# Expert tiles of 16, 8 and 4 sequences instead of 16 and 8, a rewritten router, and the last three stages in one block

## The chip, the cores and the metric

The kernel runs on one core of one Trainium2 chip, as one launch. The metric is the device time of that launch in microseconds; lower is better. The engines named below are TensorE (PE; its weight loads are PEld), VectorE (DVE), ScalarE (ACT), GpSimd (POOL) and SyncE (SP), whose queue issues all the DMAs.

## The reference, cut to what matters

```python
x = x + _L0_xattn_ref(_layernorm(x), ctx_1024, Wq, Wkv)     # x: 128 sequences x 32 rows x 256
x = x + _L0_attn_ref(_layernorm(x), Wq, Wk, Wv)             # retention: a decayed sum over t, times Q
x = x + _L0_ffn_ref(_layernorm(x), W1, b1, W2, b2, Wa, Wb)

def _L0_ffn_ref(x, W1, b1, W2, b2, Wa, Wb):
    pooled = x.mean(axis=1)
    h = jnp.tanh(pooled @ W1 + b1)
    probs = jax.nn.softmax(h @ W2 + b2, axis=-1)             # 8 experts
    top_p, top_i = jax.lax.top_k(probs, 3)
    top_w = top_p / top_p.sum(axis=-1, keepdims=True)
    w = jnp.einsum('bk,bke->be', top_w, jax.nn.one_hot(top_i, 8))
    zone_outputs = 0
    for e in range(8):                                       # Wa[e]: 256x1024, Wb[e]: 1024x256
        z = jax.nn.gelu(x @ Wa[e]) @ Wb[e]
        zone_outputs = zone_outputs + z * w[:, e, None, None]
    return x + zone_outputs
```

Each of the 128 sequences goes to three experts, so there are 384 jobs of 32 rows each.

## The kernel before

The program has four blocks in a row, each of which all engines leave together: attention (L99 to about L530), `middle` (retention, the norm ahead of the experts, the router), `experts` and `finish`.

**Router (end of `middle`, L862 to L947).** From the logits DVE works out, in a chain in which each instruction waits for the one ahead of it, which three experts a sequence takes, its place among the sequences of the same expert, and from that a slot. The jobs of an expert are put into slots, and the slots into tiles that belong to one expert: 23 big tiles of 16 slots (512 columns) and then 9 middle tiles of 8 (256 columns), 32 tiles and 440 slots in all, whatever the data; slots that no job takes work on a column range of zeros (PAD). The table `plan` says for each slot which columns it reads and which expert its tile has; `slot_w` holds the weights of the jobs.

**Experts.** TensorE multiplies in a format that keeps only the upper part of a float (fp32r). So each operand is split into a part `hi` and a rest `lo`, and each product takes three matmuls (hi·hi, hi·lo, lo·hi). For a tile `t`, with `fc` counting eight pieces of 128 hidden columns:

- SP loads the 2 MB of weights of the tile's expert in four parts of 512 KB into `raw_a` and `raw_b`, as soon as the part of the tile before has been split (L1042).
- POOL gathers the tile's columns out of `xnT` into `cols` (L1071), one copy per slot, and writes the rests of the weights (`low_part`, L1020): all four for a big tile, three for a middle one.
- ACT writes the upper parts of the weights and columns (L1094, L1088) between its GELUs. It computes each GELU twice (L1103 into `h_hi`, L1104 in place).
- DVE writes the rest of each hidden piece (`h_lo`, L1133), the rest of the columns (`x_lo`, L1149), and adds the finished tile before, slot by slot, to `acc` (L1114, in five pieces at fc = 2 to 6). For middle tiles it also splits the fourth part of the weights: its upper part at fc = 6 (L1015), its rest after `h_lo` of fc = 7 (L1020). At the start of every tile it loads the slot addresses of the tile before out of `plan` into registers (L1028).
- PE runs `up(t, fc)` (L1168, 6 matmuls) and `down(t, fc-2)` (L1181, 6 matmuls) alternately. At fc = 0 and 1 of a tile the last two `down` of the tile before stand between, so `down(t, 0)` comes after `up(t, 2)`.

The tiles run in hardware loops of two tiles a turn, with some of them written out where the size changes. Ahead of the experts, SP copies `xnT` into `acc` (L695, two DMAs of 2 MB, issued as soon as the last rows are in `xnT`); then come the plan, the end of the block and the loads of the first tile.

**Finish (L1197).** PE turns `acc` back into rows, DVE adds the rows held in `out` and SP stores them.

## Time and profile before

| | us |
|---|---|
| median of 3 runs | 993.06 (992.65 to 993.29) |
| the profiled execution | 992.3 |
| its span | 990.6 |
| PE busy | 907.9 (92%) |
| PE weight loads busy | 748.6 (76%) |
| DVE busy | 555.4 (56%) |
| ACT busy | 567.8 (57%) |
| POOL busy | 474.9 (48%) |

By time, attention ends at about 278 us, `middle` with its router at about 336, the first expert matmul starts at 347.64, the first matmul with 256 columns at 850.87, and PE starts to turn `acc` back at 974.05. The busy time of PE counts a matmul until its modelled end, so that neighbouring matmuls overlap in the list: how fast they follow each other is read from the starts of rows in a row, not from their durations.

### The profile page before, as it was taken

The page shows a single profiled execution, that of the slowest core. Times are in us where ns is not written, and L with a number is a line of the kernel's source. Part 1 is how long each engine was busy: PE and PEld are TensorE (multiplying, and loading weights), DVE is VectorE, ACT ScalarE, POOL GpSimd, SP SyncE. Part 2 cuts the span into 40 slices and gives each one's busy share as a digit, 9 for nine tenths or more (in the row PEclk, how much of TensorE's full clock was granted, in tenths as well). Part 3 has the DMA queues.
Part 4 walks back from the last instruction along what each step waited for, and adds up shares of the span by engine and source line. Part 5 has one row for each costly group of instructions (what it writes and reads, how often), then busy time and mean ns, then how long its engine had stood idle before and what let it go on. Part 6 is the DMA issues. An engine that isn't in the chain of part 4 may idle for free. (4 is left out here: it accounts for less than half of the span.)

```text
span 990.6 us, 20700 instructions
## 1 busy us (share of the span) xinstructions
PE 907.9 (92%) x5754; PEld 748.6 (76%) x5754; DVE 555.4 (56%) x1440; ACT 567.8 (57%) x1074; POOL 474.9 (48%) x765
## 2 busy tenths in 40 slices
PE   6799999999937299999999999999999999998895
PEld 4578777887614178888888888888888888888885
DVE  1466666666666634555555445555554555666665
ACT  4366655665418266666666556666655566566650
POOL 3122222222155075555666565566665656577740
PEclk9999999999958589999999999999999999999998
DMA  8755444554013843222333322223333222454556
GB/s 281 243 157 173 150 143 146 166 162 149 1 65 107 263 141 106 86 85 85 93 109 97 112 97 85 85 85 106 106 100 109 87 85 88 127 166 156 167 179 224
DMA packets 83336, 128.07 MB, mean 129 GB/s; under 512 B 3810, under 2 KB 58210, under 8 KB 83042
## 3 DMA queue, kind: packets, MB, share of 16 engines
q1 hardware_dynamic: 83298, 127.61, 40.5%
q8 instruction: 17, 0.28, 0.1%
q14 instruction: 21, 0.17, 0.1%
HBM read 115.02 MB, written 8.39 MB: 125 GB/s over the span
## 5 line engine op out<-in xcount | busy, mean ns | idle before, releaser
L1133 DVE TENSOR_TENSOR h_lo<-pair,h_hi 128x512 fp32r<-128x512 f32 (+1 forms) x256 | 153.0, 611 | 285.2 <-ACT pair L1104 151.7
L1103 ACT ACTIVATE h_hi<-pair 128x512 fp32r<-128x512 f32 (+1 forms) x256 | 137.6, 537 | 235.9 <-PE pair L1168 235.9
L1020 POOL TENSOR_TENSOR wa_lo<-raw_a,wa_hi 128x1024 fp32r<-128x1024 f32 x62 | 149.9, 2417 | 158.8 <-ACT wa_hi L1094 158.8
L1168 PE MATMUL pair<-x_hi,wa_hi 128*128 128x512 f32 (+1 forms) x512 | 185.2, 362 | 11.6 <-DVE x_lo L1149 11.6
L1181 PE MATMUL pair<-h_hi,wb_hi 128*128 128x512 f32 (+1 forms) x512 | 185.9, 363 | 10.8 <-DVE h_lo L1133 10.8
L1168 PE MATMUL pair<-x_lo,wa_hi 128*128 128x512 f32 (+1 forms) x512 | 184.9, 361 | 0.0
L1168 PE MATMUL pair<-x_hi,wa_lo 128*128 128x512 f32 (+1 forms) x512 | 184.8, 361 | 0.0
L1181 PE MATMUL pair<-h_lo,wb_hi 128*128 128x512 f32 (+1 forms) x512 | 184.0, 359 | 0.0
L1181 PE MATMUL pair<-h_hi,wb_lo 128*128 128x512 f32 (+1 forms) x512 | 183.9, 359 | 0.0
L1020 POOL TENSOR_TENSOR wb_lo<-raw_b,wb_hi 128x1024 fp32r<-128x1024 f32 x55 | 144.5, 2644 | 18.3 <-ACT wb_hi L1094 18.3
L1104 ACT ACTIVATE pair<-pair 128x512 f32<-128x512 f32 (+1 forms) x256 | 136.5, 533 | 0.0
L1071 POOL COPY cols<-xnT 128x64 f32 x432 | 86.7, 256 | 84.6 <-issue 84.5
L1181 PEld LDWEIGHTS pair<-h_hi,wb_hi 128*128 128x128 f32 x512 | 96.6, 189 | 30.5 <-DVE h_lo L1133 12.6
L1168 PEld LDWEIGHTS pair<-x_hi,wa_hi 128*128 128x128 f32 x512 | 97.4, 190 | 26.9 <-issue 12.2
L1168 PEld LDWEIGHTS pair<-x_lo,wa_hi 128*128 128x128 f32 x512 | 97.4, 190 | 14.6
L1168 PEld LDWEIGHTS pair<-x_hi,wa_lo 128*128 128x128 f32 x512 | 97.3, 190 | 14.7
L1181 PEld LDWEIGHTS pair<-h_hi,wb_lo 128*128 128x128 f32 x512 | 96.7, 189 | 14.5
L1181 PEld LDWEIGHTS pair<-h_lo,wb_hi 128*128 128x128 f32 x512 | 96.7, 189 | 13.8
L1114 DVE SCALAR_TENSOR_TENSOR acc<-pair,slot_w,acc 128x64 f32 x440 | 97.0, 272 | 2.6 <-issue 2.6
L216 POOL TENSOR_SCALAR var_eps_b<-bn2b 128x1 f32<-128x1 f32 x32 | 7.1, 223 | 172.3 <-issue 87.5
L1149 DVE TENSOR_TENSOR x_lo<-cols,x_hi 128x1024 fp32r<-128x1024 f32 (+1 forms) x32 | 87.7, 2740 | 0.0
L62 PE MATMUL pair<-ident,acc 128*128 128x128 f32 x576 | 76.2, 279 | 5.8 <-PEq L1032 3.5
(206 smaller groups left out, 1198.3 us busy)
## 6 DMA issues: line engine op xcount, KB each, us to landing
acc<-in_ctx_dram SPq DMA_DIRECT2D x32, 1024.0 KB
raw_a<-in_L_ffn_Wa_dram SPq DMA_DIRECT2D x64, 512.0 KB, 3.4
raw_b<-in_L_ffn_Wb_dram SPq DMA_DIRECT2D x64, 512.0 KB, 3.9
x_all<-in_x_dram SPq DMA_DIRECT2D x8, 512.0 KB, 6.6
xnT<-in_ctx_dram SPq DMA_DIRECT2D x32, 128.0 KB
out_dram<-x_all SPq DMA_DIRECT2D x8, 512.0 KB, 3.0
acc<-xnT SPq DMA_DIRECT2D x2, 2048.0 KB, 11.7
x_rest<-out_dram SPq DMA_DIRECT2D x1, 1536.0 KB, 11.1
```

What stands on the lines that cost most here:

```text
L62: return pe.transpose(out, rows, identity)
L216: pool.tensor_scalar(var_eps[:, :], bn2[:, 1:2], EPS, None, ALU.add).then_inc(eps_added, 1)
L1020: eng.tensor_tensor(part_of(k, wa_s[q][1], wb_s[q][1]), part_of(k, raw_a, raw_b), part_of(k, wa_s[q][0], wb_s[q][0]).bitcast(F32), ALU.sub ...
L1071: last = pool.tensor_copy(cols[:, :, j * T:(j + 1) * T], m.xnT[:, :, ds(v[j], T)])
L1103: act.activation(h_s[fc % 4][0][:, 0:w], hidden, ACT.Gelu_apprx_tanh).then_inc(gelu_done[fc], 1)
L1104: act.activation(hidden, hidden, ACT.Gelu_apprx_tanh).then_inc(gelu_done[fc], 1)
L1114: last = dve.scalar_tensor_tensor(out=m.acc[:, :, ds(v[j], T)], in0=psZ_both[r][:, :, j * T:(j + 1) * T], scalar=m.slot_w[:, ds(slot_of(i, ...
L1133: dve.tensor_tensor(lo, psH[fc % 4][:, 0:w], hi.bitcast(F32), ALU.subtract).then_inc(h_lo[fc], 1)
L1149: dve.tensor_tensor(x_s[q][1][:, :, 0:w], cols[:, :, 0:w], x_s[q][0][:, :, 0:w].bitcast(F32), ALU.subtract).then_inc(x_lo, 1)
L1168: last = pe.matmul(psH[fc % 4][:, 0:w], wa_s[r][a][:, dc, fc * P:(fc + 1) * P], x_s[r][b][:, dc, 0:w], start=(n == 0), stop=(n == 2 * len( ...
L1181: last = pe.matmul(psZ[r][dc][:, 0:w], wb_s[r][a][:, fc, dc * P:(dc + 1) * P], h_s[fc % 4][b][:, 0:w], start=(fc == 0 and n == 0), stop=(f ...
```

## The change

Six things change together.

1. **Three tile sizes.** `ORDER` writes the tiles out: a small tile of 4 slots, six times (big, big, small), seven big, nine middle, one small. That is 19 big, 9 middle and 8 small tiles, 36 in all with 408 slots.
2. **Small tiles are not split.** Their weights go into buffers of their own (`own_a`, `own_b`) and their matmuls take plain fp32 operands: 4 matmuls instead of 12 per fc, with 128 columns. A GELU is computed once, and there is no `h_lo`. Where a small tile meets another size, PE runs `up` 0 and `up` 1 and then both late `down` of the tile before.
3. **The split of weights is cut and shared out anew.** The parts of `Wa` are now halves of its columns instead of halves of its rows; they are loaded and split in the order 0, 2, 1, 3. ACT writes all four upper parts (at fc = 3 to 6, after the columns at fc = 2); POOL writes the rests of three parts and DVE the rest of the fourth at fc = 7, for big and middle tiles alike. POOL gathers the columns of the tile after the next behind these. DVE adds the tile before in four pieces, each of which waits for the one ahead of it.
4. **The router is shorter.** It ranks the logits themselves, finds the three sizes with one scan, and writes first a plan of 20 slots for tiles 0 and 1 (`plan_first`), then the whole plan. The weights of the slots are worked out while tile 0 runs. ACT's tanh stands ahead of the norm of the last chunk.
5. **Order of DMAs.** SP loads the weights of tiles 0 and 1 ahead of the copy of `xnT` to `acc`, which comes next and ahead of the loads of tile 2.
6. **One block** for `middle`, `experts` and `finish`, and no loops in it. All stored rows come back into one buffer, which takes the place of a set of split weights.

The core of the diff:

```diff
+KINDS = "BMS"
+SIZE = dict(B=16, M=8, S=4)
+ORDER = "S" + "BBS" * 6 + "B" * 7 + "M" * 9 + "S"
...
+        for i in range(NCH - 1):
+            normalise(i)
...
+        act.activation(hid[:, :], psH, ACT.Tanh, bias=b1_sb[:, :]).then_inc(hid_ready, 1)
+        copy_turned(2 * NCH - 5)
+        normalise(NCH - 1)
...
+    def part_of(k, a, b):
+        return a[:, :, k * FF // 2:(k + 1) * FF // 2] if k < 2 else b[:, (k - 2) * FC // 2:(k - 1) * FC // 2, :]
...
+    def on_sp(sp):
...
+        for t in range(TILES):
+            load(t)
+            if t == 1:
+                route.parts["seed"](sp)
...
+    def on_pool(pool):
...
+        pool.wait_ge(m.xn_copied, m.xn_copies)
+        gather_own(0)
+        gather_wide(0, SIZE["B"] // 2)
+        for k in (2, 3):
+            lo_part(pool, 0, k)
+        gather_wide(1, SIZE["B"])
+        for w, t in enumerate(WIDE):
+            if w + 1 < len(WIDE):
+                set_free(pool, w + 1)
+                for k in PARTS[0:3]:
+                    lo_part(pool, w + 1, k)
+            if t + 1 < TILES and not is_wide(t + 1):
+                gather_own(t + 1)
+            if w + 2 < len(WIDE):
+                gather_wide(w + 2, size(WIDE[w + 2]))
...
+    def on_act(act):
...
+        high_x(0)
+        for fc in range(FC):
+            gelu_own(0, fc)
+            if fc >= 4:
+                high_w(0, PARTS[fc - 4])
+        route.parts["copy_weights"](act)
...
+            for fc in range(FC):
+                gelu_wide(t, fc)
+                if w < len(WIDE) and fc == 2:
+                    high_x(w)
+                if w < len(WIDE) and 3 <= fc < 7:
+                    high_w(w, PARTS[fc - 3])
...
+    def on_dve(dve):
...
+        for t in range(1, TILES + 1):
+            n = size(t - 1)
+            v = registers(dve, DVE, t - 1, 0, n)
+            if t == TILES or not is_wide(t):
+                begin_combine(t - 1)
+                for piece in range(PIECES):
+                    combine(t - 1, v, piece)
+                continue
+            w = wide_of(t) + 1
+            for fc in range(FC):
+                hi, lo = (h[:, 0:size(t) * T] for h in h_s[fc % 4])
+                dve.wait_ge(gelu_done, gelus(t, fc))
+                dve.tensor_tensor(lo, psH[fc % 4][:, 0:size(t) * T], hi.bitcast(F32), ALU.subtract).then_inc(h_lo, 1)
+                if fc == 2:
+                    begin_combine(t - 1)
+                if 2 <= fc < 2 + PIECES:
+                    combine(t - 1, v, fc - 2)
+                if fc == 4 and w < len(WIDE):
+                    low_x(w)
+                if fc == 7 and w < len(WIDE):
+                    lo_part(dve, w, PARTS[3])
...
+        def up(t, fc):
...
+            else:
+                if fc == 0:
+                    pe.wait_ge(own_ready, own_of(t) + 1)
+                if fc % 4 == 0:
+                    pe.wait_ge(own_in[fc // 4], 16 * (own_of(t) + 1))
                 for dc in range(DC):
+                    last = pe.matmul(out, own_a[:, dc, fc * P:(fc + 1) * P], cols_s[:, dc, :], start=(dc == 0),
+                                     stop=(dc == DC - 1))
```

On DVE, where one big tile ends and the next begins, this stands before (`acc` is the addition of a slot, `h_lo` the rest of a hidden piece, TENSOR_LOAD and the ISA rows load 16 slot addresses):

```order
L1114 SCALAR_TENSOR_TENSOR acc<-pair,slot_w,acc 128x2x32
L1133 TENSOR_TENSOR h_lo<-pair,h_hi 128x512
L1028 ISA
L1028 TENSOR_LOAD plan
L1028 ISA x32
L49 ISA
L1133 TENSOR_TENSOR h_lo<-pair,h_hi 128x512 x3
```

And this now, at the end of a big tile that comes after a big one:

```order
L1183 ISA
L1183 SCALAR_TENSOR_TENSOR acc<-pair,slot_w,acc 128x2x32
L1219 TENSOR_TENSOR h_lo<-pair,h_hi 128x512 x2
L1045 TENSOR_TENSOR wb_lo<-raw_b,wb_hi 128x1024
L1056 TENSOR_LOAD plan
L1056 ISA x32
L1219 TENSOR_TENSOR h_lo<-pair,h_hi 128x512 x3
```

The rest of the fourth part of the weights now stands between the last `h_lo` of a big tile and the 16 address loads, behind which the first `h_lo` of the next tile waits.

On ACT, from the end of the router into the first tile, this stood before:

```order
L788 ACTIVATE hid<-pair,b_sb 64x128
L778 ACTIVATE xnT<-pair 128x2x2x128
L791 ACTIVATE r_ex,r_total<-pair,r_nmx 128x8
L778 ACTIVATE xnT<-pair 128x2x2x128 x2
L795 ACTIVATE slot_w<-pair 128x440
L663 UNCONDITIONAL_BRANCH
L1080 UNCONDITIONAL_BRANCH
L1094 ACTIVATE wa_hi<-raw_a 128x1024 x2
L1088 ACTIVATE x_hi<-cols 128x1024
L1094 ACTIVATE wb_hi<-raw_b 128x1024 x2
L1103 ACT_TABLE_LOAD
```

And this now, from where the experts' part begins (`own_h` is the hidden piece of the small tile 0, `x_hi` the upper part of the columns of the big tile 1):

```order
L1127 ACTIVATE x_hi<-cols 128x1024
L1147 ACTIVATE own_h_2437<-pair 128x128
L1147 ACTIVATE own_h_2438<-pair 128x128
L1147 ACTIVATE own_h_2439<-pair 128x128
L1147 ACTIVATE own_h_2440<-pair 128x128
L1147 ACTIVATE own_h_2437<-pair 128x128
L1127 ACTIVATE wa_hi<-raw_a 128x2x512
L1147 ACTIVATE own_h_2438<-pair 128x128
L1127 ACTIVATE wb_hi<-raw_b 128x1024
L1147 ACTIVATE own_h_2439<-pair 128x128
L1127 ACTIVATE wa_hi<-raw_a 128x2x512
L1147 ACTIVATE own_h_2440<-pair 128x128
```

The small tile's GELUs stand behind the columns of the big tile, and its last three among the upper parts of the big tile's weights.

## Rows read from the trace of the kernel before

**Rows 1.** Busy time by stretch: us, each engine's busy time, granted clock, DMA.
```profile
347.60:850.00 502.40, 502.33 (x2193) 412.81 (x2194) 258.09 (x559) 311.25 (x483) 302.43 (x457) 0.99 0.31 97
...
347.60:360.00 12.40, 12.36 (x42) 9.96 (x43) 2.77 (x4) 8.16 (x12) 7.76 (x19) 0.76 0.43 129
```

**Rows 2.** Timeline of ACT, big and middle tiles: start, us, operation, idle before.
```profile
825.23 0.60 ACT L1103 ACTIVATE h_hi<-pair 128x512 fp32r<-128x512 f32 x1 [0.66 <-PE pair L1168]
...
846.99 0.60 ACT L1103 ACTIVATE h_hi<-pair 128x512 fp32r<-128x512 f32 x1 [0.66 <-PE pair L1168]
...
864.38 0.38 ACT L1103 ACTIVATE h_hi<-pair 128x256 fp32r<-128x256 f32 x1 [0.70 <-PE pair L1168]
865.82 0.38 ACT L1103 ACTIVATE h_hi<-pair 128x256 fp32r<-128x256 f32 x1 [0.78 <-PE pair L1168]
```

**Rows 3.** Timeline of PE in attention, fp32 matmuls with 128 columns.
```profile
230.31 1.05 PE L372 MATMUL pair<-xnT_a,qk 128*128 128x128 f32 x8
231.29 1.07 PE L380 MATMUL pair<-acc,pT 128*32 128x256 f32 x16
```

**Rows 4.** Timeline of DVE, two borders behind a big tile.
```profile
807.31 0.69 DVE L1133 TENSOR_TENSOR h_lo<-pair,h_hi 128x512 fp32r<-128x512 f32 x1 [1.12 <-ACT pair L1104]
813.10 1.29 DVE L1133 TENSOR_TENSOR h_lo<-pair,h_hi 128x512 fp32r<-128x512 f32 x2 [5.09 <-issue]
...
850.83 0.69 DVE L1133 TENSOR_TENSOR h_lo<-pair,h_hi 128x512 fp32r<-128x512 f32 x1 [0.66 <-ACT pair L1104]
...
856.41 1.08 DVE L1133 TENSOR_TENSOR h_lo<-pair,h_hi 128x256 fp32r<-128x256 f32 x3 [3.76 <-issue]
```

**Rows 5.** Groups by line and shape: the rest of the columns of big tiles.
```profile
L1149 DVE TENSOR_TENSOR x_lo<-cols,x_hi 128x1024 fp32r<-128x1024 f32 x23 | 72.1, 3133 | 0.0
```

**Rows 6.** Timeline of DVE in two middle tiles.
```profile
877.66 1.52 DVE L1015 CAST wb_hi<-raw_b 128x1024 fp32r<-128x1024 f32 x1
879.10 0.41 DVE L1133 TENSOR_TENSOR h_lo<-pair,h_hi 128x256 fp32r<-128x256 f32 x1
...
882.42 1.09 DVE L1133 TENSOR_TENSOR h_lo<-pair,h_hi 128x256 fp32r<-128x256 f32 x3 [1.77 <-issue]
...
895.29 1.09 DVE L1133 TENSOR_TENSOR h_lo<-pair,h_hi 128x256 fp32r<-128x256 f32 x3 [1.59 <-issue]
```

**Rows 7.** Timeline of PE at the border of a middle tile.
```profile
882.90 0.39 PE L1181 MATMUL pair<-h_hi,wb_hi 128*128 128x256 f32 x1 [1.22 <-DVE h_lo L1133]
```

**Rows 8.** Timeline of POOL in a middle tile.
```profile
889.21 2.41 POOL L1020 TENSOR_TENSOR wb_lo<-raw_b,wb_hi 128x1024 fp32r<-128x1024 f32 x1 [0.47 <-ACT wb_hi L1094]
891.91 2.59 POOL L1071 COPY cols<-xnT 128x64 f32 x8 [0.29 <-issue]
```

**Rows 9.** Timeline of ACT in a middle tile.
```profile
886.73 0.62 ACT L1088 ACTIVATE x_hi<-cols 128x512 fp32r<-128x512 f32 x1
...
888.09 1.04 ACT L1094 ACTIVATE wb_hi<-raw_b 128x1024 fp32r<-128x1024 f32 x1
```

**Rows 10.** Timeline from the logits to the first expert matmul, by engine.
```profile
320.65 0.36 ACT L788 ACTIVATE hid<-pair,b_sb 64x128 f32<-64x128 f32 x1
321.80 0.17 DVE L867 TENSOR_REDUCE r_mx<-pair 128x1 f32<-128x8 f32 x1 [4.19 <-PE pair L747]
...
330.86 1.17 DVE L931 TENSOR_SCALAR hot<-slot_no,slot_k 128x440 fp32r<-128x440 f32 x3
338.58 0.91 SPq L1042 DMA_DIRECT2D raw_a<-in_L_ffn_Wa_dram  x2
...
347.64 0.77 PE L1168 MATMUL pair<-x_hi,wa_hi 128*128 128x512 f32 x1 [11.63 <-DVE x_lo L1149]
```

**Rows 11.** Tile acc from 320 to 352 us: landing of its two DMAs.
```profile
DMA to landing us min/median/max: 8.7/11.7/14.8
```

**Rows 12.** Tile raw_a, same stretch: landing of its four DMAs.
```profile
DMA to landing us min/median/max: 3.5/4.1/4.9
```

**Rows 13.** Timeline of DVE at the last addition.
```profile
972.10 1.63 DVE L1114 SCALAR_TENSOR_TENSOR acc<-pair,slot_w,acc 128x64 f32 x8 [2.62 <-issue]
```

1073 lines of the change are left out of this document (567 added, 506 removed).

## The prediction, made before the changed kernel was run

> **What bounds the kernel now.** I read the busy times by stretch first. In the stretch of the big tiles, 347.6 to 850 us, PE is busy for 502.33 of 502.40 us, and ACT, DVE and POOL for 50 to 62% of it [rows 1]: matmul time is the bound there, half of the run. The timeline of ACT gives PE's pace, since each GELU waits for the `up` of its piece: eight pieces from 825.23 to 846.99 are 21.76 us for a big tile, 0.2267 us for each of its 96 matmuls. In a middle tile the pieces follow in 1.44 us where nothing holds PE, 11.52 us for a tile [rows 2]. But from the first `h_lo` of one middle tile to that of the next it takes 12.87 us (882.42 to 895.29) [rows 6], and PE sits idle for 1.22 us before `down(t, 0)`, released by DVE's `h_lo` [rows 7]. So the nine middle tiles are bound by a ring through DVE. Third come the 25.8 us from the logits (321.80) to the first expert matmul (347.64), in which PE does little [rows 10]: a chain through DVE, the DMAs and the split of the first weights.
>
> **Four big tiles out.** 4 x 21.76 = 87.0 us of PE time on the path [rows 1, 2]. This term is sure, since the tile counts don't depend on the data.
>
> **Eight small tiles in.** Attention has the same matmul (plain fp32, 128 columns, 128 x 128 weights): the trace counts each as two records, and 8 records take 0.98 us (230.31 to 231.29), 0.1225 us each, in a stretch with PE at full pace [rows 3]. A small tile has 8 x 4 = 32 matmuls, 64 records, 7.84 us. Seven of them stand in the flow: 54.9 us. Their other work hides: POOL gathers 4 slots; ACT computes 8 short GELUs; SP loads their weights a group (51 us) ahead. Behind a big tile DVE has the tail of that tile, 5.6 us of address loads from its last `h_lo` [rows 4], and 16 additions of about 0.2 us (8 in 1.63) [rows 13], done about 10.6 us after the last `up`. PE asks for that only after 5.4 us of late `down` and four blocks, 5.9 us of small tile and the first three `up` of the next, some 16 us. So I take 0 for the borders. Bounds: nothing and 1.22 us each, the idle at a middle tile's border as the nearest row [rows 7]; at seven tiles 0 to +9. A gain is excluded, since PE has no idle there to give back [rows 1].
>
> **The border between big tiles.** At 12 borders of big with big and one of big with middle (behind the others stands a small tile, with the slack above) DVE now has the rest of the fourth part of the weights between `h_lo(7)` and the address loads. The rows show this very order once before: 807.31 to 813.10, without it, is 5.79 us from `h_lo(7)` to the next `h_lo(0)`; 850.83 to 856.41, with it, is 5.58 us [rows 4]. The loads run on the sequencer beside the pass. I take 0. If the two added up, the price would be up to 3.13 us, what the like pass over 1024 elements takes beside POOL's work [rows 5].
>
> **The nine middle tiles.** DVE loses the upper part of the fourth weights part (1.52 us) ahead of `h_lo(7)` [rows 6]. Without it `h_lo(7)` would start about 1.0 us earlier and so would all behind it; a ring of 12.87 - 1.0 = 11.9 us is left, and with the 1.04 us that ACT takes over ahead of GELU 7 [rows 9], some 12.1. But a second ring becomes longer. POOL now gathers tile t+2 behind the three rests of tile t+1; ACT puts that gather's `x_hi` ahead of all its upper parts; these release the rests. In order: `x_hi` 0.6, a pair of GELUs 0.6, an upper part 1.04 [rows 9], three rests of 2.41, the gather 0.29 + 2.59 [rows 8], and some 0.2 of signals: 12.5 us. I worked out the slack in it: the gather begins the stretch 3 to 4 us early and loses about half a microsecond a tile, so three or four tiles run at 12.1 and the rest at 12.5, with the last two free. Nine tiles: 103.7 + 0.95 at the first + 3 x 0.6 + 5 x 1.0 = 111.5, against 103.7 + 9 x 1.35 (12.87 - 11.52) = 115.9 and 0.9 more at the first before, 5.3 less; I take -5. Bounds: every tile at 11.52, -13; a ring of 13.5, +4.
>
> **The start.** The tanh no longer waits behind the last norm (ACT, 320.65): the logits come 2.1 us earlier. From there to the slots DVE needed 9.06 us for 41 small instructions (to 330.86), and SP's first load was issued 7.7 us after those, at 338.58, through the plan and the end of the block [rows 10]. Now 27 small instructions stand there, some on more elements, with about 1 us of waiting for the counts: 7.2 us, slots at 326.9. A table of 20 slots, three short matmuls and the first plan take 1.1 us, SP's register load 1.3: the first load at 329.3. Its first part lands 3.5 to 4 us later [rows 12], at 333. But tile 0 can't use it. ACT's first act is the upper part of the *big* tile's columns, and DVE gathers half of these only after the whole plan, the slot weights and eight address loads, at 337.1; the GELUs of tile 0 start at 338.3. With the clock low, as it is for the first six microseconds before (0.76 mean over 12.4 us [rows 1]), the small tile takes until about 347, with ACT splitting tile 1 in between, and the slot weights' matmuls take 1.2 us more. `down(1, 0)` comes at 354.15; before it was at 354.55. So the small tile 0 costs nothing and the shorter router gains nothing: -0.4. Against it stands the queue: SP has put 4 MB of weights and 4 MB of copy ahead of the weights of tile 2. The copy's second part landed 14.8 us after its issue [rows 11]; less some 1.3 us until bytes move, 4.19 MB took 13.5 us, 310 GB/s. At that rate tile 2's first part lands at about 359.5, while ACT wants it at 358.2 for its place behind GELU 3 and PE has 5.4 us of slack there: no stall. Bounds: a rate of 275 GB/s makes it 363.5 and a stall of 2 us, with a late copy that DVE waits for another 3; the whole small tile exposed is +8; on the other side -4, if `high_x` comes sooner.
>
> **The end.** Before the last eight additions DVE sat 2.62 us idle on "issue", its address loads, after which they took 1.63 us [rows 13]. Now four slots are left, their addresses are loaded while PE is in the small tile, and the four pieces wait for one another (about 0.38 each): from the last `down` to the first transpose 1.9 instead of 3.5 us, -1.6. The rest of the finish is as it was; its rows come back while the last two tiles run.
>
> **Sum**, against the profiled execution's 992.3 us: -87.0 + 54.9 - 5.0 - 0.4 - 1.6 = -39.1, that is 953.2. The median of the runs is 0.8 above that execution, so 954.0.
>
> **Rivals.**
> *The start stalls.* Tile 2's weights or the copy come late, or tile 0 is exposed: 3 to 8 us more, 957 to 962. For it: 8 MB in one queue behind a plan that is only 9 us earlier. Against: the slack of 5.4 us in each piece.
> *Small borders cost.* ACT or DVE can't turn from one kind of tile to the other in time: up to 1.2 us at seven tiles, on one side or both, 957 to 971. For it: DVE's long tail behind a big tile. Against: the order puts both late `down` behind two `up`.
> *The middle tiles gain nothing or lose.* The ring through POOL at 13 to 13.5 us: 959 to 963.
> *The pass and the loads on DVE add up.* At a big border DVE is already just in time: 5.79 us behind `h_lo(7)` against 5.44 us of other PE blocks plus what a piece is ahead. If the address loads begin only when the pass over `wb_lo` is done, 13 borders cost 2.41 (POOL's time for it [rows 8]) to 3.13 us each: 985 to 994. The Trainium skill (GPSIMD Engine Reference, "Key points") says that GpSimd shares its SBUF interfaces with VectorE and contends with instructions of VectorE that have two SBUF inputs; the trace agrees in the long `x_lo` of [rows 5], and the rule speaks against moving this pass to VectorE. Against its being felt stands the pair of distances in [rows 4].
> *The other side: the clock falls in the small tiles.* PE's granted clock has a level of 1.2 beside that of 2.4 GHz, and it stood low when the experts began behind a long pause: 0.76 on the mean of 12.4 us, which is 3.0 us lost [rows 1]. If the plain fp32 matmuls or the short waits at the small tiles bring it down, a small tile takes 15.7 us and the big one behind it loses the 3.0 again: 10.8 us at seven tiles, +76, giving 1030. It decides from 5.6 us a small tile (39.1 / 7). For it: small tiles wait for three engines in short turns. Against: the same matmuls run at 0.1225 us, the full pace, in attention [rows 3].
>
> **How the numbers follow.** Forecast 0.53 (948 to 958); faster than 948, with the middle tiles at PE's pace and a better start, 0.09; the start 0.12; borders 0.11; middle tiles 0.06; DVE adding up 0.05; the clock 0.04. The range 944 to 970 leaves out the last two and the far part of the fast end. About 0.2%, 2 us, is what a measurement of this kernel can tell from no change. Faster: all but the clock and the far end of DVE's case, 0.94; same 0.01; slower 0.05.
>
> **What would show it.** Big tiles at 21.76 us between the GELUs of like pieces, with wb_lo and the loads between and at most 5.8 us from `h_lo(7)` to `h_lo(0)`; the L1265 and L1290 matmuls at 0.1225 us, and 7.8 us of them a tile; middle tiles at 12.1 and then 12.5 us, released by POOL's rests or the gather; the first `up` of tile 1 near 346.7 and tile 2's weights near 359.5. I am wrong if PE shows idle at the big or small borders, if its granted clock falls in the small tiles, or if the first `up` of the middle tiles isn't near 850.9 - 0.4 - 87.0 + 47.0 (six small tiles) = 810.5 (before it was at 850.87).

## The result, and the profile after

The changed kernel takes 943.36 us, median of four runs (942.39 to 944.92); the kernel before took 992.86 beside it (992.28 to 993.29). The ratio is 0.9503, interval 0.9487 to 0.952: 49.5 us less, where the forecast was 39.1 less and 944 the low end of its range. The direction was right and none of the named rivals came; the sizes were off. What came is the case to which the forecast gave 0.09, faster than 948, though not by middle tiles at PE's pace. The profiled execution's span fell from 990.6 to 941.1 us, the same 49.5.

The page after, its first part and the line of the clock:

```profile
PE 872.7 (93%) x5882; PEld 732.2 (78%) x5882; DVE 531.3 (56%) x1367; ACT 537.6 (57%) x1063; POOL 398.6 (42%) x710
...
PEclk9999999999985779999999999999999999999999
```

Line numbers of the changed kernel: `h_lo` L1219, GELU L1154/1155, wide `up` L1256 and `down` L1283, small `up` L1265 and `down` L1290, GELU of a small tile L1147, gather L1064, rest of the weights L1045, upper parts L1127, addition L1183, transposes L83.

The stretch of the big tiles, by the view of busy time that [rows 1] show of before: PE is busy in all of it, at full clock. So no border between tiles, large or small, costs PE a wait.

```profile
349.50:799.40 449.90, 449.90 (x2178) 379.57 (x2179) 228.25 (x503) 267.99 (x444) 217.42 (x385) 1.00 0.38 120
```

A big tile is unchanged. ACT's GELUs 0 of two big tiles in a row are 21.76 us apart, as in [rows 2]:

```profile
713.96 0.60 ACT L1154 ACTIVATE h_hi<-pair 128x512 fp32r<-128x512 f32 x1 [1.63 <-PE pair L1256]
...
735.72 0.60 ACT L1154 ACTIVATE h_hi<-pair 128x512 fp32r<-128x512 f32 x1 [1.63 <-PE pair L1256]
```

PE at the third tile's end shows what a small tile costs (x4 are the records of one `up` or `down`): each takes 0.445 us, 0.111 us a record, where [rows 3] had led to 0.1225. With the 7.19 us that `s_three` below gives for a tile, the six between big tiles cost 43.1 us, not 47.0.

```profile
391.33 0.61 PE L1290 MATMUL pair<-own_h,own_b 128*128 128x128 f32 x4
391.78 0.61 PE L1265 MATMUL pair<-cols_s,own_a 128*128 128x128 f32 x4
392.23 0.61 PE L1290 MATMUL pair<-own_h,own_b 128*128 128x128 f32 x4
```

At the start PE has its first small matmul at 330.96, the first `up` of the big tile at 342.13 (forecast 346.7) and `down(1, 0)` at 349.50 (forecast 354.15; before 354.55). In brackets the idle before a row and what ended it. At about 339.4 an `up` or `down` of the small tile goes from 0.85 to 0.445 us, when the granted clock goes from 1.2 to 2.4 GHz (0.55 on the mean of 337 to 339.5, 1.00 in 339.5 to 342):

```profile
330.96 2.90 PE L1265 MATMUL pair<-cols_s,own_a 128*128 128x128 f32 x12 [3.89 <-DMA own_a<-in_L_ffn_Wa_dram]
335.36 1.22 PE L1290 MATMUL pair<-own_h,own_b 128*128 128x128 f32 x4 [1.50 <-ACT own_h L1147]
336.37 1.06 PE L1265 MATMUL pair<-cols_s,own_a 128*128 128x128 f32 x4
...
339.53 0.61 PE L1265 MATMUL pair<-cols_s,own_a 128*128 128x128 f32 x4
339.98 0.61 PE L1290 MATMUL pair<-own_h,own_b 128*128 128x128 f32 x4
...
342.13 0.48 PE L1256 MATMUL pair<-x_hi,wa_hi 128*128 128x512 f32 x1
...
345.79 1.36 PE L804 MATMUL pair<-hot,wide 128*128 128x408 f32 x6
...
349.50 0.47 PE L1283 MATMUL pair<-h_hi,wb_hi 128*128 128x512 f32 x1 [0.97 <-issue]
```

In the nine middle tiles PE still waits once a tile, 0.83 to 0.99 us, with a tile in 12.57 us (before 13.0 on the mean, and 1.22 at the row of [rows 7]). The rows of PE, and of DVE and POOL beside one border (818.09):

```profile
805.52 0.35 PE L1283 MATMUL pair<-h_hi,wb_hi 128*128 128x256 f32 x1 [0.99 <-issue]
...
818.09 0.36 PE L1283 MATMUL pair<-h_hi,wb_hi 128*128 128x256 f32 x1 [0.83 <-issue]
```

```profile
814.32 3.34 DVE L1045 TENSOR_TENSOR wb_lo<-raw_b,wb_hi 128x1024 fp32r<-128x1024 f32 x1
817.58 1.07 DVE L1219 TENSOR_TENSOR h_lo<-pair,h_hi 128x256 fp32r<-128x256 f32 x3
```

```profile
814.18 2.40 POOL L1045 TENSOR_TENSOR wa_lo<-raw_a,wa_hi 128x1024 fp32r<-128x1024 f32 x1
816.52 2.48 POOL L1064 COPY cols<-xnT 128x64 f32 x8
```

DVE's `h_lo(0)` (817.58) comes straight behind `wb_lo`, which takes 3.34 us there. For 2.26 us of it POOL's third rest (814.18) runs beside it; the gather comes behind that. It is the rest that makes the pass long, not the gather: before the change the same pass ran beside a gather too (the one at 891.91 in [rows 8]), and took 1.27 us.

```profile
892.42 1.27 DVE L1020 TENSOR_TENSOR wb_lo<-raw_b,wb_hi 128x1024 fp32r<-128x1024 f32 x1
```

All nine such passes of before took 1.21 to 1.27 us; in the changed kernel the eight that run beside the third rest, all in middle tiles, take 3.33 to 3.36. The address loads that the forecast looked at are hidden in the long pass.

The end: the last additions of DVE, which [rows 13] had at 972.10 behind 2.62 us of address loads, and the first transpose:

```profile
923.02 1.54 DVE L1183 SCALAR_TENSOR_TENSOR acc<-pair,slot_w,acc 128x64 f32 x4 [3.02 <-PE pair L1290]
```

```profile
924.62 1.64 PE L83 MATMUL pair<-ident,acc 128*128 128x128 f32 x13 [1.73 <-DVE acc L1183]
```

**Where the 49.5 us went**, by the marks `down` of the first big tile, `down` of the first and of the last middle tile, and first transpose (before: 354.55, 856.89, 960.87, 974.05; after: 349.50, 805.52, 906.15, 924.62):

| stretch | before | after | difference | forecast |
|---|---|---|---|---|
| to the first big `down` | 354.55 | 349.50 | -5.1 | -0.4 |
| big and six small tiles | 502.34 | 456.02 | -46.3 | -40.0 |
| of it: 4 big out | | | -87.0 | -87.0 |
| of it: 6 small in, 7.19 each | | | +43.1 | +47.0 |
| of it: nothing forecast | | | -2.4 | 0 |
| eight steps of middle tiles | 103.98 | 100.63 | -3.4 | -5 |
| last middle `down(t, 0)` to transposes | 13.18 | 18.47 | +5.3 | +6.2 |
| finish | 16.55 | 16.48 | -0.1 | 0 |

Of the -5.1 at the start 0.7 stands ahead of the router and isn't the change's: the router's first matmul stands at 317.75 in the trace of before and at 317.01 in that of after, within what it varies from run to run. From there to the first big `down` it is 36.80 us before and 32.49 after, 4.3 less.

The 2.4 us that were not forecast have a place. The kernel before ran its big tiles in a loop of two tiles; the changed one writes all tiles out. In the trace of before every second big tile takes 22.04 us instead of 21.76 (nine of them between 436 and 809 us, 2.5 us). DVE, timeline of before, one border inside the loop's body and the next between two passes:

```profile
413.06 0.69 DVE L1133 TENSOR_TENSOR h_lo<-pair,h_hi 128x512 fp32r<-128x512 f32 x1 [1.12 <-ACT pair L1104]
418.85 1.29 DVE L1133 TENSOR_TENSOR h_lo<-pair,h_hi 128x512 fp32r<-128x512 f32 x2 [5.10 <-issue]
...
434.82 0.69 DVE L1133 TENSOR_TENSOR h_lo<-pair,h_hi 128x512 fp32r<-128x512 f32 x1 [1.12 <-ACT pair L1104]
441.03 1.29 DVE L1133 TENSOR_TENSOR h_lo<-pair,h_hi 128x512 fp32r<-128x512 f32 x2 [5.51 <-issue]
```

From `h_lo(7)` to `h_lo(0)` it is 5.79 us inside, 6.21 us between passes. PE waits for the second, by a gap that no idle mark shows: the `down` at 441.86 stands 0.42 us behind the matmul before it, instead of 0.23.

```profile
441.44 0.39 PE L1168 MATMUL pair<-x_hi,wa_lo 128*128 128x512 f32 x1
441.86 0.49 PE L1181 MATMUL pair<-h_hi,wb_hi 128*128 128x512 f32 x1
```

No kernel was run with the loop alone put back, so this cause rests on the two traces. [rows 4] happened to show a border inside the body (5.79), and so it was missed.

### The profile page after: what moved, and what is told of

Its sections match the earlier page's. It is cut to its first block, busy times and chain, and to the rows that moved or that the text cites. A ratio compares the mean times of both kernels' runs of the same rounds, so it can differ in the third digit from the quotient of the medians.

```text
span 941.1 us, 20456 instructions
## 1 busy us (share of the span) xinstructions
PE 872.7 (93%) x5882; PEld 732.2 (78%) x5882; DVE 531.3 (56%) x1367; ACT 537.6 (57%) x1063; POOL 398.6 (42%) x710
## 4 chain that ended last, share of the span: by engine, by line
PE 63%; DVE 4%; issue 2%; ACT 0%; DVEq 0%; ACTq 0%
PE pair L1283 28%; PE pair L1256 27%; PE pair L1290 3%; PE pair L1265 3%; DVE x_rows L1346 1%; DVE bn L861 1%; DVE ret_q L852 1%; PE pair L83 1%; PE pair L749 0%; DVE pool_w L873 0%; DVEq L1056 0%; PE pair L741 0%; ACT ret_q L812 0%; DVE bn L865 0%; DVE x_all L856 0%
## 5 line engine op out<-in xcount | busy, mean ns | idle before, releaser
L1219 DVE TENSOR_TENSOR h_lo<-pair,h_hi 128x512 fp32r<-128x512 f32 (+1 forms) x224 | 132.2, 601 | 230.3 <-ACT pair L1155 226.4
L1045 POOL TENSOR_TENSOR wa_lo<-raw_a,wa_hi 128x1024 fp32r<-128x1024 f32 x54 | 136.9, 2535 | 211.1 <-ACT wa_hi L1127 211.1
L1154 ACT ACTIVATE h_hi<-pair 128x512 fp32r<-128x512 f32 (+1 forms) x224 | 118.6, 529 | 165.4 <-PE pair L1256 164.5
L1283 PE MATMUL pair<-h_hi,wb_hi 128*128 128x512 f32 (+1 forms) x448 | 160.4, 358 | 8.7 <-issue 8.7
L1256 PE MATMUL pair<-x_hi,wa_hi 128*128 128x512 f32 (+1 forms) x448 | 160.2, 357 | 0.0
L1256 PE MATMUL pair<-x_lo,wa_hi 128*128 128x512 f32 (+1 forms) x448 | 159.1, 355 | 0.0
L1283 PE MATMUL pair<-h_lo,wb_hi 128*128 128x512 f32 (+1 forms) x448 | 159.1, 355 | 0.0
L1256 PE MATMUL pair<-x_hi,wa_lo 128*128 128x512 f32 (+1 forms) x448 | 159.0, 355 | 0.0
L1283 PE MATMUL pair<-h_hi,wb_lo 128*128 128x512 f32 (+1 forms) x448 | 159.0, 355 | 0.0
L1183 DVE SCALAR_TENSOR_TENSOR acc<-pair,slot_w,acc 128x64 f32 x408 | 90.6, 275 | 33.9 <-PE pair L1290 27.2
L1064 POOL COPY cols<-xnT 128x64 f32 x368 | 82.1, 276 | 48.5 <-issue 48.5
L1283 PEld LDWEIGHTS pair<-h_hi,wb_hi 128*128 128x128 f32 x448 | 84.7, 189 | 22.5 <-issue 10.6
L1256 PEld LDWEIGHTS pair<-x_hi,wa_lo 128*128 128x128 f32 x448 | 84.7, 189 | 12.0
L1283 PEld LDWEIGHTS pair<-h_hi,wb_lo 128*128 128x128 f32 x448 | 84.6, 189 | 11.9
L1256 PEld LDWEIGHTS pair<-x_lo,wa_hi 128*128 128x128 f32 x448 | 84.7, 189 | 11.5
L1256 PEld LDWEIGHTS pair<-x_hi,wa_hi 128*128 128x128 f32 x448 | 84.7, 189 | 11.5
L1283 PEld LDWEIGHTS pair<-h_lo,wb_hi 128*128 128x128 f32 x448 | 84.7, 189 | 11.4
L1045 POOL TENSOR_TENSOR wb_lo<-raw_b,wb_hi 128x1024 fp32r<-128x1024 f32 x29 | 80.5, 2779 | 14.1 <-ACT wb_hi L1127 14.1
L83 PE MATMUL pair<-ident,acc 128*128 128x128 f32 x576 | 74.2, 274 | 3.7 <-DVE acc L1183 1.7
L411 ACT ACTIVATE xnT<-pair 128x512 f32<-128x512 f32 x96 | 53.9, 597 | 29.2 <-PE pair L83 29.2
```

The source lines that it names most:

```text
L83: return pe.transpose(out, rows, identity)
L411: copy = lambda o, i: act.activation(o, i, ACT.Copy)
L1045: eng.tensor_tensor(part_of(k, wa_s[q][1], wb_s[q][1]), part_of(k, raw_a, raw_b), part_of(k, wa_s[q][0], wb_s[q][0]).bitcast(F32), ALU.sub ...
L1064: last = eng.tensor_copy(dst[:, :, (first + j) * T:(first + j + 1) * T], m.xnT[:, :, ds(v[j], T)])
L1154: act.activation(h_s[fc % 4][0][:, 0:n], hidden, ACT.Gelu_apprx_tanh).then_inc(gelu_done, 1)
L1183: last = dve.scalar_tensor_tensor(out=m.acc[:, :, ds(v[j], T)], in0=psZ_both[t % 2][:, :, j * T:(j + 1) * T], scalar=m.slot_w[:, slot_of(t ...
```

## The experiments

All are edits of the changed kernel and are compared with its 943.36 us; each also had the kernel before on its chip. The attention ahead of the router ends up to 2.2 us earlier or later from run to run (the router's first matmul, L777, stands at 316.68 to 318.91 in these traces), so what concerns the start is read from L777 on: in the changed kernel 317.01 to 349.50, 32.49 us. This stretch varies too. In the eight runs that leave the start as it is, it is 32.13 to 32.64 us in six, where the granted clock rises 21 to 22 us behind L777 as in the changed kernel (read in windows of half a us), and 31.09 and 31.14 in `r_pool` and `end_s`, where it rises at 17.5. So a difference under 1.5 us at the start says little unless the clock rises at the same place, and each edit of the start has one trace.

**What a small tile costs: three tests and a miss**

`s_double`: six more small tiles.
```
-ORDER = "S" + "BBS" * 6 + "B" * 7 + "M" * 9 + "S"
+ORDER = "S" + "BSBS" * 6 + "B" * 7 + "M" * 9 + "S"
```


> Six more small tiles, one behind every second of the first twelve big ones (their slots stay empty, their work is the same). If a small tile costs what the changed kernel's trace shows between down(1, 0) at 349.50 and the first down of a middle tile at 805.52 (456.02 us, less 19 big tiles as the kernel before had 23 in 502.34, over six small ones: 6.8 us), the time is 943.4 + 41 = 984, and PE shows no idle at a border. If the forecast's 7.84 us held, with some of it hidden by chance in the changed kernel, it is 943.4 + 47 = 990. If one big tile between two small ones is too little for the queues of VectorE or GpSimd, PE shows idle at the borders and the time lies above 990.

1082.61 us (1079.98 to 1085.1): 139 us more, far from all three numbers. The two largest waits of PE from 345 us on (engine, tile, line, released by: us, times, longest), and its busy time from 400 to 450:

```profile
PE pair L1265 <- issue: 46.1, 12, 3.9
PE pair L1283 <- DVE h_lo L1219: 15.3, 12, 1.9
```

```profile
400.00:450.00 50.00, 40.98 (x198) 34.29 (x197) 18.03 (x36) 20.14 (x38) 22.77 (x45) 0.90 0.25 85
```

With one big tile between two small ones each small tile waits 3.85 us. POOL's timeline shows what for: the rests of the next big tile start only at 433.80, after 22.56 us of waiting, and the gather of the small tile's columns, behind them in POOL's order, at 441.77.

```profile
433.80 2.37 POOL L1045 TENSOR_TENSOR wa_lo<-raw_a,wa_hi 128x1024 fp32r<-128x1024 f32 x1 [22.56 <-ACT wa_hi L1127]
...
441.77 1.76 POOL L1064 COPY cols_s<-xnT 128x64 f32 x4
```

The upper part that releases those rests waited 5.57 us for its weights: SP had issued them at 424.76, behind the small tile's own, which wait for the last `down` of the small tile before (421.99). So by these rows one queue in order, SP's, carries the wait over to the big tile's weights; no run moved these loads, so this is read and not tested. And the clock falls with it (0.90 in the stretch shown, 0.50 from 444 to 448 behind the wait): the two rivals that the prediction named, borders that cost and a clock that falls in small tiles, are both real, but at one big tile between them, not at two. The waits are 46.1 + 15.3 = 61 us, six tiles 43; the other 35 are what is left, about 3 us for each of 12 restarts at the low clock.

`s_three`: three more, with two big ones between.
```
+ORDER = "S" + "BBS" * 9 + "B" + "M" * 9 + "S"
```


> Three more small tiles, again with two big ones between each two (in s_double, with one between, each small tile waited 3.85 us for its columns, behind weights that SP had queued behind the last small tile, and the clock fell). If a small tile in the flow costs its records alone, 6.8 to 6.9 us as read between down(1, 0) and the first down of a middle tile, and nothing at the borders: 943.4 + 3 x 6.8 = 963.8, PE without idle in the stretch of the big tiles. If it costs 7.84 as forecast: 966.9. If a border costs on top: above 967.

965.94 us (965.57 to 966.98). In its trace `down(1, 0)` stands at 350.63 and the first `down` of a middle tile at 828.56: 477.93 us against 456.02, of which 0.35 is a longer wait at the latter. That is (21.91 - 0.35) / 3 = 7.19 us a small tile, without idle of PE in the stretch: above the 6.8 I had read and below the forecast's 7.84. (The medians give 22.6 / 3 = 7.5; the trace, which leaves the start and the end out, is the cleaner reading.) The 6.8 had the loop's 2.4 us in it.

`s_half`: 64 of 128 columns.
```
-pe.matmul(out, own_a[...], cols_s[:, dc, :], ...)
+pe.matmul(out[:, 0:64], own_a[...], cols_s[:, dc, 0:64], ...)
```
and the same in `down`.


> The matmuls of the small tiles go over 64 of their 128 columns, so half of their result is left out; weights, GELUs, gathers and additions stay. If their price is the columns (0.111 us for a record of 128 columns), a small tile falls from 6.8 to about 3.4 to 3.7 us and the time by 7 x 3.2 = 22 us, to 921. If it is the loading of the 128 x 128 weights behind each record, it stays at 943. In between, with a floor from the weights below 0.111 us, the pitch of a record shows the floor.

949.6 us (949.18 to 949.8), slower than with all the columns. Four records take 0.445 us as before, and the clock rose later, by the view of busy time of this run and then of the changed kernel (the number behind the five engines is the granted clock):

```profile
340.00:345.00 5.00, 5.00 (x25) 5.00 (x25) 1.82 (x2) 3.55 (x7) 2.25 (x1) 0.50 1.08 434
345.00:350.00 5.00, 5.00 (x15) 4.03 (x15) 1.18 (x1) 1.08 (x2) 2.47 (x2) 0.50 0.99 423
```

```profile
340.00:345.00 5.00, 5.00 (x35) 4.48 (x34) 3.56 (x2) 3.75 (x7) 3.41 (x2) 1.00 1.01 422
345.00:350.00 5.00, 4.03 (x23) 3.42 (x22) 1.06 (x3) 2.81 (x6) 2.31 (x1) 1.00 0.96 408
```

PE is busy in all of 340 to 345 in both. The clock rose 32.3 us behind L777 here, and 17.5 to 22.2 behind it in the changed kernel and the runs with its start.

`s_half_later`: the same, but tile 0 whole.
```
+wd = lambda t: NS if t == 0 else 64
```


> As s_half, but tile 0 computes all its 128 columns; the seven small tiles behind it compute 64 (half of their result is left out). In s_half four records of 64 columns followed in 0.445 us, as those of 128 do, and the granted clock stood at 0.50 to about 350 us, ten longer than in the changed kernel. Theory: the loading of the weights sets the price of a record, and the 6 us that s_half lost are the clock in tile 0 alone. Then this is 943.4, no faster and no slower. If the slower time came from the small tiles in the flow, it is 949 again; if columns counted there, it is under 935.

944.88 us (943.87 to 945.41): the 6 us were the clock in tile 0, and in the seven tiles behind it half of the columns saves nothing:

```profile
392.13 0.61 PE L1292 MATMUL pair<-own_h,own_b 128*128 128x64 f32 x4
392.58 0.61 PE L1267 MATMUL pair<-cols_s,own_a 128*128 128x64 f32 x4
393.02 0.61 PE L1292 MATMUL pair<-own_h,own_b 128*128 128x64 f32 x4
```

So the columns don't set a small record's 0.111 us at 64 of them. That the weights do is what is left, but it isn't cleanly shown: in `tile0_thin` below, records with 8 instead of 128 columns of weights and all 128 moving columns keep their pace too (0.214 us each at the low clock, as with 128). So neither halving the one nor thinning the other helps alone; why stays open.

**What holds the middle tiles: two rings, one of them real**

`r_dve`: DVE's pass over the fourth part moves.
```
-                if fc == 7 and w < len(WIDE):
-                    lo_part(dve, w, PARTS[3])
                 if fc == 2:
+                    if w > 1:
+                        lo_part(dve, w - 1, PARTS[3])
                     begin_combine(t - 1)
```


> VectorE subtracts the fourth part of the weights two pieces into the next tile instead of ahead of that tile's first h_lo. Theory D, a ring through ScalarE and VectorE (upper part, GELU 7, h_lo(7), 3.34 us of wb_lo, h_lo(0), down(0)) sets the 12.57 us of a middle tile: then the wait of 0.83 us at down(0) goes and a middle tile takes 11.5 to 12.1 us, the time falls by 4 to 9 us, to 934 to 939. Theory P, the ring through GpSimd (three rests 7.5, gather 2.5, x_hi 0.6, a pair of GELUs 0.7, upper part 1.05 and signals: 12.57) sets it by itself: 943, with the idle of PE at another place. Both rings are as long: 943 here, and less only where both are relieved.

938.38 us (937.88 to 938.9), 5.0 less. PE waits no more from one middle tile to the next: from 345 to 925 us two waits are left ahead of a `down`, one in tile 1 and one in the first middle tile, beside that for the last addition.

```profile
PE pair L1283 <- issue: 2.0, 2, 1.0
PE pair L83 <- DVE acc L1183: 1.7, 1, 1.7
```

The pass now takes 1.22 us, since POOL runs no rest beside it, and the gather 1.48, since it no longer meets the pass:

```profile
819.84 1.22 DVE L1045 TENSOR_TENSOR wb_lo<-raw_b,wb_hi 128x1024 fp32r<-128x1024 f32 x1
```

```profile
829.88 1.48 POOL L1064 COPY cols<-xnT 128x64 f32 x8
```

`r_pool`: POOL's gather ahead of its third rest.
```
-                for k in PARTS[0:3]:
+                for k in PARTS[0:2]:
                     lo_part(pool, w + 1, k)
+                if w + 2 < len(WIDE) and ORDER[t] == "M":
+                    gather_wide(w + 2, size(WIDE[w + 2]))
+                lo_part(pool, w + 1, PARTS[2])
```


> In the middle tiles GpSimd gathers tile t+2 behind the second of its three rests instead of behind the third; the work is the same. The gather then ends 2.4 us earlier and ScalarE's x_hi no longer waits for it. Theory P (GpSimd's ring sets the 12.57 us): its ring loses its third rest, 2.4 us, a middle tile falls to what VectorE's ring or PE's 11.52 allow, 2 to 9 us less in all. Theory D: 943, the wait of PE for h_lo stays at 0.83 us a tile. Both rings as long: 943 here.

942.59 us (942.1 to 943.82), the same within the runs' spread; from the first middle `down` (804.46) to the transposes (923.55) 119.09 us, against 119.10. The earlier gather gains nothing. But this run doesn't clear POOL, for it swaps one wait for another. In six of the eight tiles the pass is back at 1.21 to 1.23 us, beside the gather now, and `h_lo(0)` comes 2.5 us behind its start, behind the 8 address loads, instead of 3.3. In exchange POOL's third rest ends later, the part of `raw_a` that it reads is loaded later, and ACT waits for that load in five tiles, 4.1 us together:

```profile
826.15 1.21 DVE L1045 TENSOR_TENSOR wb_lo<-raw_b,wb_hi 128x1024 fp32r<-128x1024 f32 x1
```

```profile
825.66 2.51 POOL L1064 COPY cols<-xnT 128x64 f32 x8 [0.64 <-issue]
```

```profile
822.66 1.06 ACT L1130 ACTIVATE wa_hi<-raw_a 128x1024 fp32r<-128x1024 f32 x1 [0.95 <-DMA raw_a<-in_L_ffn_Wa_dram]
```

`r_both`: both edits.


> Both edits to the middle tiles' rings at once: VectorE's subtraction of the fourth part two pieces into the next tile, GpSimd's gather behind its second rest. If both rings are 12.57 us long, only this run moves: a middle tile at 11.5 to 12.1 us, 4 to 9 us less than 943.4 in all. If one of them alone sets the pace, this equals the better of the two single edits. If neither does (a ring through ScalarE alone, 16 GELU passes, an x_hi and four upper parts), it stays at 943.

939.38 us (938.88 to 941.27), no better than `r_dve` alone; PE's waits are back in part:

```profile
PE pair L1286 <- issue: 4.3, 6, 1.0
```

The earlier gather gains nothing once DVE's pass is out of the way, and it has a price: ACT waits again for reloaded weights, in three tiles (0.57, 0.30 and 0.61 us).

`inter`: each middle tile between two big ones.
```
+ORDER = "S" + "BMBS" * 6 + "BM" * 3 + "B" * 4 + "S"
```


> The same 19 big, 9 middle and 8 small tiles, with each middle tile between two big ones. If the 1.06 us that a middle tile takes over PE's 11.52 us comes only from nine in a row, the engines' work of a tile (some 12.5 us) averages with the big tiles' slack, PE has no idle and the time is 943.4 - 9 = 934. If a single middle tile behind a big one also waits (the first of the nine waited 0.99 us at its down(0)), nine times 0.9 stay and the time is 942 to 944. Slower if the weights of a middle tile's successor don't land in the 11.5 us it gives them: PE shows idle released by w_hi or w_lo.

949.77 us (948.66 to 950.73), 6.4 slower. Nine waits, 10.7 us:

```profile
PE pair L1283 <- issue: 10.7, 9, 1.4
```

A middle tile behind a big one has 16 addresses to load ahead of its `h_lo(0)`, and its short `up` don't cover them; in a row it has 8. The wait is there though DVE's pass isn't long at such a border, and `r_dve` keeps it too (0.99). Of the 6.4 us 3.0 are additional waits of this kind and 0.9 a longer wait for the last addition (2.63 instead of 1.73); the other 2.5 lie in slightly wider spacing of matmuls, and I didn't find out why. The forecast had this wait once, 0.95 at the first middle tile; here it is paid nine times.

**The start**

`tanh_back`: the tanh behind the last norm, as before the change.
```
+        copy_turned(2 * NCH - 5)
+        normalise(NCH - 1)
         act.wait_ge(m.router_loaded, 64)
         act.wait_ge(h_done, 1)
         act.activation(hid[:, :], psH, ACT.Tanh, bias=b1_sb[:, :])
-        copy_turned(2 * NCH - 5)
-        normalise(NCH - 1)
```


> The tanh stands behind the last group's norm again, as it did before the change; the rest of the new router stays. If the logits set the start (logits, 27 small instructions, plan, gathers, first upper part), all behind moves by the norm's 2.06 to 2.9 us: 943.4 + 2.5 = 946. If the weights' landing or the seed sets it, the time stays at 943.

945.1 us (943.15 to 945.27); from L777 (318.73) to `down(1, 0)` (351.87) 33.14 us: 0.65 more than the 32.49, and 0.5 above the highest of the unedited starts, with the clock's rise at the same place (22.8). So this edit bought some 0.7 us, not 2.1.

`late_plan`: the first two tiles' plan written just ahead of the whole plan.
```
-            if k == 0:
-                dve.wait_ge(first_done, 1)
-                to_plan(m.plan_first, psFirst, FIRST)
...
+        dve.wait_ge(first_done, 1)
+        to_plan(m.plan_first, psFirst, FIRST)
         dve.wait_ge(col_done, 1)
```


> VectorE writes the plan of the first two tiles just ahead of the whole plan, about 1.9 us later (behind two more tables and the weights' chain); the same instructions. If the early plan is what made the start short, SP's first load, the weights and all behind come 1.9 us later: 943.4 + 1.9 = 945.3. If something else gates tile 0 and tile 1 (ScalarE's x_hi at 334.09 behind VectorE's gather, which stands behind the whole plan in either order), PE loses only what the first weights' landing now exceeds it by: 0 to 0.6 us, 943.4 to 944.

943.17 us (942.43 to 944.65); from 318.54 to 350.33, 31.79 us. The first weights came later (first small matmul 15.34 us behind L777 instead of 13.95). That isn't a gain of 0.7: the clock rose 18.5 us behind L777 here, early as in `r_pool` and `end_s`, and against their 31.1 us the late plan costs 0.7. ACT's x_hi stands 17.0 us behind L777 here and 17.1 in the changed kernel, ahead of tile 0's GELUs, so tile 0's weights mostly wait when they are early. But ACT waits 1.26 us here for the first part of `raw_a`, for which it doesn't wait there. So I take from it that the early plan is worth some 0.7 us, not its 1.9.

`tile0_thin`: tile 0's matmuls cut to 16 of 8 weight columns.
```
+if t == 0:
+    pe.matmul(out[0:8, :], own_a[:, 0, fc * P:fc * P + 8], cols_s[:, 0, :], start=True, stop=True)
```
and the same in `down`.


> Tile 0's 32 matmuls are cut to 16 with 8 columns of weights each (its result is left out); weights, GELUs, gathers and additions stay. If tile 0 is hidden behind the first big tile's weights (landing, upper part 339.35, rest 340.43 to 341.65), down(1, 0) comes at most 1 us sooner, and PE, idle in place of the small tile, begins tile 1 at the low clock, which takes back 2 to 3 us: 943 to 946, never under 942. If tile 0 stands on the path with its 10 us from 331 to 342, the time falls by several us, to 936 to 940.

941.09 us (940.47 to 941.41), 2.3 less; 316.68 to 347.00 is 30.32 us, 2.2 less. The clock rises at the same place as in the changed kernel (22.8 behind L777), so 2.2 us is what tile 0's matmuls cost: not the forecast's 0, and between the two cases expected.

`slotw`: the slot weights' matmuls, and ACT's copy of them, ahead of tile 0.
```
+        route.parts["slot_weights"](pe)
         for t in range(TILES):
...
+        route.parts["copy_weights"](act)
         high_x(0)
```


> The slot weights' six matmuls stand ahead of tile 0, where PE sits idle for 3.9 us until the first weights land, and ScalarE's copy of them ahead of its first x_hi, where it sits idle for 9.6 us. The copy no longer stands ahead of GELU (1, 0), so down(1, 0), at 349.50, comes 1.2 us (the six matmuls) plus up to 0.97 us (the wait for h_lo) earlier: 941.3 to 942.2. It costs instead if the six matmuls, at the low clock, end after the weights land at 330.96: then tile 0 starts up to 1.5 us later, but it waits for x_hi at 335.05 anyway.

943.18 us (940.48 to 943.49); from 318.91 to 348.92, 30.01 us, 2.5 less, of which 0.8 is lost again by the first middle `down` (805.76). The median shows only 0.2, since the router began 1.9 us later in the trace. How much of the 2.5 is the clock isn't told apart: it rose 15 us behind L777, earlier than in any unedited start.

**The end**

`end_s`: the last small tile ahead of the middle ones.
```
+ORDER = "S" + "BBS" * 6 + "B" * 7 + "S" + "M" * 9
```


> The last small tile stands ahead of the nine middle ones; a middle tile is the last. The end's gain goes: from the last tile's first down to the first transpose the changed kernel took 5.3 us more than the kernel before for 7.2 us of small tile, 1.9 less in the rest; so +1.9. The first middle tile now stands behind a small one, whose 4 addresses load in 1.2 us instead of 5: its wait of 0.99 us goes: 943.4 + 1.9 - 1.0 = 944.3. If the end's 1.9 us are something else (the reloading of rows for instance), 942.4.

945.19 us (944.0 to 945.85), as expected within 0.9, but helped by a start that is 1.35 us shorter than the changed kernel's. From `down(1, 0)` (348.68) to the first transpose it is 576.96 us, 1.8 more: the transpose waits 4.28 instead of 1.73 us for the last addition, and the wait at the first middle tile is gone. The finish takes another 1.1 us more, which wasn't followed.

```profile
925.64 8.82 PE L83 MATMUL pair<-ident,acc 128*128 128x128 f32 x64 [4.28 <-DVE acc L1183]
```

**Better versions**

`best1`: `r_dve` and `slotw` together.


> The two edits that worked apart: VectorE's fourth part two pieces into the next tile (5.0 us less), the slot weights ahead of tile 0 (2.5 us less from the router's first matmul to down(1, 0) in its trace, 0.2 in its median, whose attention began the router 1.9 us later). They touch different stretches, so they add up: 936 to 938. If the slot weights' gain was only of that one trace: 938.4.

936.67 us (935.65 to 936.86), ratio to the kernel before 0.9426 (0.9411 to 0.9442): 6.7 us faster than the changed kernel, as expected.

`best2`: `best1`, and ACT's order in tile 0.
```
-        high_x(0)
         for fc in range(FC):
             gelu_own(0, fc)
-            if fc >= 4:
-                high_w(0, PARTS[fc - 4])
+            if fc == 1:
+                high_x(0)
+            if fc >= 3 and fc < 7:
+                high_w(0, PARTS[fc - 3])
```


> best1 with another order of ScalarE in tile 0: GELUs 0 and 1 ahead of x_hi of the first big tile, which waits for VectorE's gather until 334.09, and the upper parts of tile 1's weights one GELU sooner each. PE's idle of 1.50 us before down(0, 0) goes and VectorE gets the first upper part up to 1.5 us sooner: 1.5 to 2.5 us less than best1, 934 to 936. If the weights' landing (own_b, raw_a) or the low clock sets tile 0, it equals best1. It is slower if ScalarE now waits for raw_a ahead of a GELU that PE wants, or if PE's granted clock rises later.

937.52 us (936.8 to 938.46), no gain. PE now waits 1.23 and 0.32 us for GELUs that stand behind the upper parts, and 2.1 us for `h_lo` in tile 1.

`best3`: `best1`, with the addresses loaded in four parts.
```
-            v = registers(dve, DVE, t - 1, 0, n)
...
+                if 1 <= fc < 1 + PIECES:
+                    v += registers(dve, DVE, t - 1, (fc - 1) * n // PIECES, n // PIECES)
```


> best1, with VectorE's addresses loaded in four parts, each ahead of the additions that use them, instead of all ahead of h_lo(0). The wait of 0.98 us at the first middle tile, which followed 16 address loads, goes: 936.7 - 1.0 = 935.7. The 1.4 us wait for h_lo in tile 1 may stay. If the parts delay an h_lo in a middle tile (2 loads, 0.6 us, ahead of each of four), PE shows idle there and the time is 937 or above.

935.48 us (935.15 to 938.97), ratio 0.9426 (0.9408 to 0.9443): not to be told from `best1`. The wait after the 16 loads is gone, but three waits for `h_lo`, 4.3 us, stand in its place in the trace, which is of the slowest of the four executions (938.97; the others 935.15 to 935.68).

## Why the prediction was off

**Four big tiles out**: right to the hundredth, 21.76 us each.

**The small tile** was the first mis-sized term: "0.1225 us each, in a stretch with PE at full pace", so 7.84 us; it measures 7.19. One group of eight records, bordered by other shapes, was taken for a pace: the next row's start, from which I took 0.98 us, includes the turn to another shape. Seven tiles, 4.6 us too much (the six in the flow 3.9). Borders at 0 were right with two big tiles between, shown by PE's 449.90 of 449.90 us and by `s_three`; `s_double` shows how near the other side was. The sign that the forecast had named, the first `up` of the middle tiles near 810.5, came at 799.46: 4.7 us of that are the start, 3.9 this term and 2.4 the loop.

**The pass and the loads on DVE**: 0 at the big borders, as forecast. The Trainium skill (GPSIMD Engine Reference, "Key points") has GpSimd contend for its shared SBUF interfaces with VectorE's instructions of two SBUF inputs, and this case's traces agree with it in the middle tiles, where it did cost: `wb_lo` takes 3.34 us beside POOL's third rest and 1.22 alone. Beside the gather it takes 1.21 to 1.27, so the gather doesn't lengthen it; the gather takes 2.48 beside the pass and 1.48 alone.

**The middle tiles** were forecast at -5, from a ring through POOL of 12.5 us. They came at 12.57 a tile, so the size looks right, but in part by luck. The step that failed is "a ring of 12.87 - 1.0 = 11.9 us is left": it kept DVE's `wb_lo` at its old 1.2 us. `h_lo(7)` did come 0.7 us earlier (8.96 us behind `h_lo(0)` instead of 9.67). But POOL's third rest, which was over before the pass began (889.21 + 2.41 against 892.42), now starts 0.14 us ahead of it, and the pass takes 3.34: `h_lo(0)` comes 3.60 us behind `h_lo(7)` instead of 3.20. With the 2.87 us that `r_pool` shows at this place the ring would have been the forecast's 11.8. `r_dve`, which takes the pass out of this place, takes PE's wait away. The ring that the rows of after show is GELU 3 (819.79), an upper part, POOL's three rests (821.56 to 829.2), the end of DVE's pass (830.2), `h_lo(0)`, `down` (830.68) and `up`. The forecast's ring, through gather and x_hi, is as good as equal: x_hi ends at 819.66, 0.13 us ahead of GELU 3. `r_dve` shortens both, since the gather falls to 1.48, and `r_pool` brings a wait of its own, so no run tells the two apart. The first four tiles "at 12.1" don't exist, and that is the 1.6 us missing from -5.

**The start** was the largest miss, -5.1 instead of -0.4, and 45% of the whole error. The step that failed is "DVE gathers half of these only after the whole plan, the slot weights and eight address loads, at 337.1; the GELUs of tile 0 start at 338.3". They start at 335.05:

```profile
334.09 1.06 ACT L1127 ACTIVATE x_hi<-cols 128x1024 fp32r<-128x1024 f32 x1 [9.59 <-DVE cols L1064]
335.05 0.59 ACT L1147 ACTIVATE own_h<-pair 128x128 f32<-128x128 f32 x3
...
339.35 1.05 ACT L1127 ACTIVATE wa_hi<-raw_a 128x1024 fp32r<-128x1024 f32 x1
```

DVE's 27 instructions from the logits took 6.1 us (318.88 to 324.94), not 7.2, and the logits came 2.9 us earlier, not 2.1; together 1.9 us of the 3.2; the other 1.3 are in the plan and the address loads behind it. Of the 2.9 us 0.7 is the attention that ended earlier in this trace, which is chance, so the 2.1 were right. A further 1.4 us (4.6 at the first `up` of tile 1) stand in tile 0 itself: I let it run at the low clock to its end, and the clock rose at 339.4, in its middle. Of the edits that were tried apart, the tanh's place and the early plan are worth some 0.7 us each, and tile 0 costs 2.2; how the rest of the start's gain splits over the shorter chain and the single block was not tried, so this cause stays open in part.

**The loop** was not in the sum at all: 2.4 us, read from the two traces and not tested apart.

**The end**: -1.6 forecast, and 5.3 - 7.19 = -1.9 measured; `end_s` gives +1.8 up to the transposes, net of the 1.0 that its first middle tile saves, so the small tile's place at the end is worth 2.8 there.

## What to carry to other kernels

Take the pace of an operation from a run of like rows in a row, not from one group between two others, and look at every border of a kind (with and without a jump of the loop), not at the one that the window happens to hold. A ring whose length fits the period isn't yet the ring that binds: move one piece of each and see which moves the time, look in the trace for the new wait that the move brings, and look among the pieces for one that now meets another engine's pass. A short tile at the start stood mostly in time that the low clock and the wait for weights took anyway (its matmuls cost 2.2 us there). Further ones need room: with two big tiles between two of them one more cost 7 us, with one big tile between 23.
